# Signals of TensorE in the relational passes of a graph network carried by a drain instead of by the last matmul

**Profile.** The page is one execution under the profiler, slowest core; times in us unless marked ns, Lnnn a source line. Parts: engine busy times, 40 slices in busy tenths (PEclk is TensorE's granted clock), DMA queues, the critical chain, the costliest instruction groups (busy, mean ns, idle before and its releaser), DMA issues.

```text
span 4533.0 us, 48781 instructions
## 1 busy us (share of the span) xinstructions
PE 3205.6 (71%) x14171; PEld 1922.6 (42%) x14171; DVE 1891.3 (42%) x4736; ACT 1225.6 (27%) x2949; POOL 3134.6 (69%) x3305
## 2 busy tenths in 40 slices
PE   9997778777775787878776444444444677777777
PEld 4444444444343343434333222222222566666666
DVE  4445555554553333333333222222222555555554
ACT  2231111111111111111111000000001576767776
POOL 2135777777775777777775777777775777777775
PEclk9997888888887888888888666666666888888888
DMA  6545666666664444544444344444443444444443
GB/s 214 188 179 195 200 220 210 210 204 207 215 201 158 150 157 151 159 149 158 150 149 131 112 115 116 115 117 115 116 115 97 116 120 119 118 118 120 120 118 88
DMA packets 239996, 680.98 MB, mean 150 GB/s; under 512 B 60188, under 2 KB 111988, under 8 KB 215028
## 3 DMA queue, kind: packets, MB, share of 16 engines
q0 software_dynamic: 152400, 419.03, 32.5%
q1 hardware_dynamic: 73256, 245.85, 14.9%
q10 hardware_dynamic: 14076, 12.93, 1.0%
HBM read 501.99 MB, written 175.58 MB: 149 GB/s over the span
## 4 chain that ended last, share of the span: by engine, by line
POOL 53%; PE 19%; issue 19%; ACT 3%; DMA 3%; DVE 2%; ACTq 0%; DVEq 0%; POOLq 0%; SPq 0%
POOL ring L674 53%; PE bank L1659 10%; PE pair_ps L1864 4%; DMA ring<-table,code 2%; ACT masks L1565 2%; PE bank L1814 1%; PE both_sums L1767 1%; PE bank L1820 1%; ACT wide L1542 1%; PE pair_ps L1753 1%; DVE chunk_max L1382 0%; DVE wide L1306 0%; PE turn_root L1644 0%; PE turn_root L1659 0%; ACT stage L1581 0%
## 5 line engine op out<-in xcount | busy, mean ns | idle before, releaser
L674 POOL DMA_INDIRECT ring<-table,code x2361 | 2308.9, 978 | 836.6 <-issue 749.3
L1659 PE MATMUL bank<-wide,xT 128*128 128x512 f32 x2352 | 1200.7, 669 | 3.6 <-ACT xT L1445 3.6
L1753 PE MATMUL pair_ps<-ring,masks 128*32 128x256 f32 x4722 | 464.9, 487 | 1036.0 <-DMA ring<-table,code 1026.9
L674 POOL DMA_INDIRECT ring<-h_table,code x787 | 749.2, 952 | 272.1 <-issue 258.2
L1659 PEld LDWEIGHTS bank<-wide,xT 128*128 128x128 f32 x2352 | 497.6, 218 | 656.7 <-issue 651.3
L1501 ACT COPY masks<-pair_ps 128x512 f32<-128x512 f32 x297 | 173.2, 583 | 1883.0 <-PE pair_ps L1753 1883.0
L1753 PEld LDWEIGHTS pair_ps<-ring,masks 128*32 128x32 f32 x4722 | 123.1, 120 | 1260.4 <-issue 1170.8
L1864 PE MATMUL pair_ps<-ring,stage 128*128 x1764 | 507.7, 437 | 36.5 <-ACT stage L1581 36.3
L1767 PE MATMUL both_sums<-masks 128*128 128x256 f32 x2058 | 482.7, 387 | 1.6 <-ACT masks L1501 1.6
L1767 PEld LDWEIGHTS both_sums<-masks 128*128 128x128 f32 x2058 | 409.5, 199 | 65.5 <-issue 3.3
L1864 PEld LDWEIGHTS pair_ps<-ring,stage 128*128 128x128 f32 x1764 | 370.9, 222 | 97.3 <-issue 46.2
(11 more groups left out here) (247 smaller groups left out, 2654.7 us busy)
## 6 DMA issues: line engine op xcount, KB each, us to landing
table<-stage SPq DMA_DIRECT2D x144, 1024.0 KB
back<-table SPq DMA_DIRECT2D x49, 1024.0 KB, 7.1
ring<-table,code POOLq DMA_INDIRECT x2361
ring<-h_table,code POOLq DMA_INDIRECT x787
h_table<-stage SPq DMA_DIRECT2D x49, 130.0 KB, 2.6
back<-h_table ACTq DMA_DIRECT2D x49, 130.0 KB
features<-xT SPq DMA_DIRECT2D x49, 128.0 KB, 4.0
first_T<-features SPq DMA_DIRECT2D x49, 128.0 KB
```

What stands on the lines that cost most here:

```text
L674: pool.indirect_dma_start(slot(c % RING, width), None, table, bass.IndirectOffsetOnAxis(ap=code[:, c:c + 1], axis=0)).then_inc(landed[n % ...
L1659: last = nc.tensor.matmul(bank[q][:, 0:width], xT[:, b, k, :], weights[:, k, 512 * q:512 * q + width], start=(k == 0), stop=(k == K - 1))
L1753: last = nc.tensor.matmul(pair_ps[p % 2][at_row:at_row + WINDOW, q % PAIR * D:(q % PAIR + 1) * D], window_masks(k)[:, c % CHUNKS_AT_ONCE, ...
```

**Starting point.**

- time, median of 3: 4536.81 us (4533.57 to 4538.83)
- profiled execution: 4534.72 us, span 4533.0 us
- TensorE matmul busy: 3205.6 us (71%)
- GpSimd busy: 3134.6 us (69%)
- VectorE / ScalarE busy: 1891.3 us (42%) / 1225.6 us (27%)
- chain that ended last: GpSimd 53%, TensorE 19%, issue 19%
- granted TensorE clock, mean: 0.811

**Task.**

```python
h = relu(layernorm(x))                       # 6250 x 256, float32
# three relational layers, 8 edge types, 106250 edges
for l in range(3):
    xr  = einsum('nd,rde->rne', h, W_rel[l])
    agg = segment_sum(xr[edge_type, src], dst)
    h   = relu(agg + h @ W_root[l] + bias[l])
x = x + h
# one attention layer over the same edges
h = relu(layernorm(x)) @ Wv + bv
e = (h @ wq + bq)[src] + (h @ wk + bk)[dst]
c = where(e > 0, e, 0.2 * e)
attn = softmax of c over the edges of each dst
out  = x + segment_sum(h[src] * attn, dst)
```

**Modification.** In the relational passes five signals of TensorE change their carrier: the one after each quad, the one after each tile's sum, the one after the turning of a tile, the one after each bank of a transform, and the one after the product with Wv. Before, the last matmul (or transpose) of the group raises the semaphore. After, a drain of TensorE is issued behind it and raises it. The first stage, `far_conv` and the attention keep the signals that they had. The order of the work, its data and the counts of the semaphores stay.

```diff
@@ -1638,13 +1638,13 @@
         def _(pe):
             pe.wait_ge(consts_ready, CONSTS)
 
-            def turn(use, b):
+            def turn(use, b, drained=False):
                 pe.wait_ge(z_ready[b], CREDIT + use + 1)
                 for k in range(K):
                     last = nc.tensor.transpose(turn_ps[:, k, :], z[:, b, k * P:(k + 1) * P], ident[:, :])
-                last.then_inc(turned[b], 1)
-
-            def transform(step, use, b, banks, first=False, lead=False, between=None):
+                (pe.drain() if drained else last).then_inc(turned[b], 1)
+
+            def transform(step, use, b, banks, first=False, lead=False, between=None, drained=False):
                 found = None
                 if banks[0] == 0:
                     pe.wait_ge(xT_ready[b], use + 1)
@@ -1659,7 +1659,7 @@
                         last = nc.tensor.matmul(bank[q][:, 0:width], xT[:, b, k, :],
                                                 weights[:, k, 512 * q:512 * q + width],
                                                 start=(k == 0), stop=(k == K - 1))
-                    last.then_inc(transformed[b], 2 if first and q == NB - 2 else 1)
+                    (pe.drain() if drained else last).then_inc(transformed[b], 2 if first and q == NB - 2 else 1)
                     if q == 0 and between:
                         found = between()
                 return found
@@ -1753,7 +1753,7 @@
                             last = nc.tensor.matmul(pair_ps[p % 2][at_row:at_row + WINDOW, q % PAIR * D:(q % PAIR + 1) * D],
                                                     window_masks(k)[:, c % CHUNKS_AT_ONCE, :], slot(c % RING, D),
                                                     start=True, stop=True)
-                        last.then_inc(quad_done, 1)
+                        pe.drain().then_inc(quad_done, 1)
 
             def sum_tile(l, i, j, b):
                 pe.wait_ge(tile_masked, l * NT + i + 1)
@@ -1766,10 +1766,10 @@
                 for s in range(SPAN):
                     last = nc.tensor.matmul(sum_ps[b][:, 0:D], masks[:, b, s, :], quad_sums(first_quad(i) + s),
                                             start=(s == 0 and l > 0), stop=(s == SPAN - 1))
-                last.then_inc(added, 1)
+                pe.drain().then_inc(added, 1)
 
             def turn_sum(l, j, b):
-                turn((l + 1) * USES[b] + j, b)
+                turn((l + 1) * USES[b] + j, b, drained=True)
 
             for l in range(L - 1):
                 far_conv(l)
@@ -1782,7 +1782,7 @@
                         turn_sum(l, j, b)
                     sum_windows(l, late)
                     if i:
-                        transform((l + 1) * NT + i - 1, (l + 1) * USES[b] + j, b, AHEAD + REST)
+                        transform((l + 1) * NT + i - 1, (l + 1) * USES[b] + j, b, AHEAD + REST, drained=True)
                     if i < NT:
                         sum_tile(l, i, i // 2, i % 2)
 
@@ -1795,14 +1795,14 @@
                 for k in range(K):
                     last = nc.tensor.matmul(bank[b][:, 0:D], xT[:, b, k, :], wv_sb[:, k, :],
                                             start=(k == 0), stop=(k == K - 1))
-                last.then_inc(h_ready[b], 1)
+                pe.drain().then_inc(h_ready[b], 1)
 
             for i in range(NT + 1):
                 early, late = new_pairs(i) if i < NT else ((), ())
                 sum_windows(L - 1, early)
                 if i:
                     j, b = divmod(i - 1, 2)
-                    turn(L * USES[b] + j, b)
+                    turn(L * USES[b] + j, b, drained=True)
                 sum_windows(L - 1, late)
                 if i:
                     to_h(j, b)
```

**After the run.** Run time stayed within half a per cent, up by 0.36%.

The changed kernel takes 4554.13 us (4547.49 to 4557.41, 9 runs) against 4537.89 us of the kernel before (4531.28 to 4543.85, 9 runs): a ratio of 1.0036, interval 1.0026 to 1.0047, or 16 us more. The profiled execution took 4551.20 us with a span of 4549.4 us.

A forecast was written before the change was run, and what follows sets the result against it. GpSimd's gathers were taken to bound the relational passes, TensorE alone their ends. Drains at the ends add 8.8 us for two passes and 1.8 us for the third, 10.6 us: 4547 us, slower by 0.23%, range 4536 to 4580.

The forecast's parts named there:

- GpSimd bounds the inside of the passes: In the three relational passes: GpSimd, issuing 787 gathers a pass, one each 1.28 us, sets the pace despite the drains.
- The sum behind it: Inside the first two passes: 11 drains add 2.4 us a tile, which fits into TensorE's 4.4 us of slack.
- the loss lies in the ends: At pass ends GpSimd waits for tables and TensorE alone is the chain: 4.4, 4.4 and 1.8 us, 10.6 us together.
- the price of a drain: On TensorE: each drain costs 0.22 us, because the next weight load (218 or 199 ns) no longer hides.
- The number of drains that count: About 20 drains on the TensorE chain ending each of the first two passes, some 8 at the third.
- the way to an end that is not slower: Pass ends already wait, so a drain costs some 0.05 us, time stays 4538 us; chance of within 0.2%: 0.42.
- The third end: End of the third relational pass, in the smaller product: some 8 drains, 1.8 us.
- The feared ways to a much slower kernel: In the first two passes: the 4.4 us of slack used up, TensorE the bound, 4590 us or more; no separate chance.
- a drain over 0.4 us: Drains this dear use up the slack in the first two passes, TensorE bounds them: 4590 us or more; no separate chance.
- a lower clock in the passes: Added gaps lower TensorE's granted clock, the slack is used up: 4590 us or more; no separate chance.

**Why the prediction came out right, and which term was too small.**

**The main cause.** The change costs 16 us (4554.13 against 4537.89 us, ratio 1.0036, interval 1.0026 to 1.0047) because a drain stops TensorE from running one group of matmuls into the next, and at the end of each relational pass TensorE is the chain on which GpSimd, out of work, waits for the next table. With the drains left out of the last three tiles of each pass alone, the kernel took 4537.62 us against 4538.87 us of before (ratio 0.9998, interval 0.9989 to 1.0007); with the drains in those tiles only, it took 4552.20 us (1.0031, interval 1.0019 to 1.0042). In the profiles GpSimd's gaps between passes grew from 38.08, 36.51 and 24.56 us to 46.28, 41.35 and 28.50 us, 16.98 us in all, while its three gathering stretches stayed at 3027 us together.

**That GpSimd bounds the inside of the passes: right.** It was argued from 744 gathers at 974 ns with 227 us of issue time in 950 us. With 1,361 of the 1,424 drains kept, all inside the passes, no loss was measurable. The sum behind it does not hold as it stands. The prediction set 2.4 us of drains a tile against 4.4 us of slack. By the 0.43 us measured, 11 drains would be 4.7 us where none hides behind another wait, more than the slack. TensorE's wait for gathers in the second pass fell from 205.9 to 97.1 us: 108.8 us, or 2.3 us a tile, were used up, and room was left. That this is nearly the 2.4 us of the prediction is luck, since the price behind it was half of the measured one. In the same stretch the granted clock rose from 0.83 to 0.91, which was not in the sum either and makes the products shorter; how much of the room it made was not measured.

**That the loss lies in the ends: right, its size too small.** 10.6 us were forecast there, 4.4 us for each of the first two ends and 1.8 us for the third; they measured 8.2, 4.8 and 3.9 us, 17.0 us together. That 16 us lie as near to 10.6 us as they do is in part luck: the price of a drain was too small and the number of them that count too large, and 48 drains (20, 20 and 8) at the measured 0.43 us would have been 20.6 us.

**The price of a drain: too small by half.** This is the mis-sized term. 0.22 us was taken from the length of a weight load that would no longer hide (218 and 199 ns). Measured from start to start at the end of the second pass, five drains lengthen the way from the transform to the sum from 7.84 to 9.97 us, 0.43 us each. Between two banks of 512 columns it is a little more: in the kernel before, the weight loads of a transform start 0.43 us apart (2446.40, 2446.83, 2447.26 us and so on), so four products, a bank, took 1.72 us from start to start, and with the drains they take 2.18 us, 0.46 us more.

The step that missed is to take the length of the weight load for the whole price. By the trace it is the smaller part. The drain has a record of its own; the rest is read from starts around it. In the bank of four products that starts at 2457.48 us it ends 0.61 us after the last product's start, where the next product would have started after 0.43 us: 0.18 us go with waiting until the products in flight are done. The next weight load starts 0.18 us after the drain's end, its product 0.03 us later, and the second product comes 0.08 us later than in a continuous run. Before, the weights of the next bank were loaded beside the last product of the bank ahead, 0.43 us early. Of the 0.18 us from the drain's end to the load, most goes with the semaphore wait that stands there (TensorE waits for the bank to be free): behind the 1,176 drains followed by one such instruction the load starts 0.18 us after the drain's end (median), behind the 245 with none it is 0.05 us. Before, such waits were issued ahead (three of them in the first 0.3 us of the transform) and stood in no one's way. A second drain put behind the first adds 0.07 to 0.08 us, and its own record is 0.01 us long.

The Trainium skill, TensorE: Matmul & The Clock Gate, "Step-by-step: what each phase is for", has a mechanism for two of these parts: the drain of one matmul (there the way of the last column through the array, not the instruction) overlaps the fill of the next, and the next weights are loaded while the current product runs. For the weight loads the trace agrees by its starts (0.43 us ahead before, 0.03 us after a drain); how much of the 0.18 us spent on the products in flight is that overlap no run here shows.

**The number of drains that count: too large, which made up for part of that.** 20 were taken to lie on the chain at the end of each of the first two passes. Where TensorE waits for ScalarE or VectorE anyway, a drain costs 0.02 us (turned tile to transform, 0.90 against 0.92 us) to 0.10 us (sum to turned tile, 3.70 against 3.80 us). So the way to an end that is not slower that the prediction feared, drains that cost some 0.05 us because the end waits anyway, holds for these few and not for the banks. The second end grew by 4.8 us where 20 x 0.43 would be 8.6 us. There the clock gave something back as well: the first transform of the chain took 8.41 us before (7.13 us is its length at the full clock), and its four banks took the full-clock 1.96 us each after. With drains in the last tiles only, TensorE waited 3.6 us for a gather just ahead of that transform (1.1 us with all drains), its first bank took 3.56 us, and the end grew by 7.1 us.

**The first end held something that was not in the sum.** From the first of its three transforms to the last it grew from 33.8 to 40.1 us, 6.3 us. The other 1.9 us are backlog: when GpSimd issued its last gather, TensorE was 1.96 us from beginning that first transform, against 0.07 us before.

**The third end depends on the clock.** With drains only in the last tiles it grew by 1.7 us, close to the 1.8 us forecast, at a granted clock of 0.76 against 0.78 before. With drains everywhere it grew by 3.9 us at 0.68 (by 3.8 us, also at 0.68, where the last matmul signalled and the drain stood behind it), and its two sums took 5.01 and 4.95 us instead of 3.42 and 4.07 us. With the drains everywhere but there, the clock at that end was 0.77, so drains ahead of it are not by themselves what lowers it; why it fell to 0.68 with both stays open.

**The feared ways to a much slower kernel did not come.** One was a drain over 0.4 us: it is that dear, and still neither pass became bound by TensorE. The other was a lower clock in the passes: it went up in the first two, from 0.87 to 0.92 and from 0.83 to 0.91, and was 0.66 against 0.67 in the third.

**Late signals are not the cause.** With the signal back on the last matmul and the drain issued behind it, carrying nothing, the kernel took 4555.25 us (1.0035), as the change does, and bank to bank took 2.17 us against 2.18 us. With drains behind the banks alone it took 4546.72 us (1.0017, interval 1.0008 to 1.0026), about half of the loss.

**What to carry to other kernels.**

In this kernel the price of a drain went by where it stood: 0.4 us between groups that ran back to back, next to nothing where the engine waits for another's result anyway, and nothing at all in a stretch that another engine bounds. Look for the places where the bounding engine runs dry (here the three ends of a pass, 99 of some 3,130 us), for there the chain is a different one, and a cost spread over 1,400 places was paid in 63. Where a drain is needed, look at what stands behind it: a semaphore wait that was issued ahead under the running products before comes into the open behind the drain (0.18 against 0.05 us to the next weight load). To take the price of such an instruction, measure from start to start across it in the trace, not from the length of the work that it uncovers.

**What the runs showed of the hardware that was not expected.**

- Between back-to-back groups of float32 matmuls of 512 columns at a granted clock of 1.0, that is 2.4 GHz, one drain costs 0.46 us (0.43 us on average over the five of a transform) and a second one right behind it 0.07 us more. Whether the drain or the matmul ahead of it raises the semaphore makes no measurable difference (4554.13 and 4555.25 us). Behind a drain the next weight load starts 0.05 us after the drain's recorded end, and 0.18 us after it where one semaphore wait stands between them (medians of 245 and 1,176 drains).
- Adding 11 drains to a tile raised the granted clock of TensorE in the second pass, from 0.83 to 0.91, and it fell back to 0.84 with the drains only at the ends. With the five behind the banks alone it was 0.91 too. The engine's waits for gathers in that stretch, up to 4.7 us long before, became fewer: 93 waits, 205.9 us, against 48 waits, 97.1 us, the longest 4.0 us (71 waits, 161.8 us, longest 4.2 us with the drains behind the banks alone). That work spread out with small stops keeps the clock up better than the same work done at once and followed by a long wait would fit this, but was not shown: in the third pass, where TensorE is busy 437 of 940 us, its waits for gathers fell too, from 500.4 to 365.9 us, and the clock stayed at 0.66 to 0.67 in every kernel.
